# Start-up of a fused transformer kernel: loads in another order, a clearing and a transposition at other steps, fewer clock-raising products

## The chip, the cores and the metric

The kernel runs on one core of a Trainium2 chip. A core has five engines with instruction streams of their own: TensorE (PE in the profile), VectorE (DVE), ScalarE (ACT), GpSimd (POOL) and SyncE (SP, which here only issues transfers). They meet through semaphores. The metric is device time in microseconds (us); of the kernel before, three runs gave 206.4, 205.76 and 205.12 us, with a median of 205.76 us.

## The reference

Two transformer blocks run one after the other over 16 sequences of 64 tokens with 128 channels and 16 heads of 8 channels. All arithmetic is fp32.

```
block 0: x += attn(rope(adaln(x, cond)))         # self-attention
         x += attn(rope(adaln(x, cond)), ctx)    # cross-attention, rope on ctx keys
         x += gelu(adaln(x, cond) @ w1 + b1) @ w2 + b2
block 1: shift_a, scale_a, gate_a, shift_m, scale_m, gate_m = silu(cond) @ W_mod + b_mod
         x += gate_a * (attn(modulate(ln(x))) @ W_proj + b_proj)
         x += cross attention with ln(x) and ln(ctx)
         x += gate_m * mlp(modulate(ln(x)))
adaln(x, cond): gamma, beta = cond @ w.T + b;  ln(x) * (1 + gamma) + beta
```

`adaln` needs two things before the first projection can run: the normalised rows of x, and scale and shift, which are products of the condition with a weight.

## The kernel before, in words

The 16 sequences go through in 8 pairs; a pair is one tile of 128 tokens. Six sublayers (SELF0, CROSS0, FFN0, SELF1, CROSS1, FFN1) times 8 pairs make 48 items, numbered g. All engines run the same loop over steps t from -2 on, written out by hand, with items at fixed lags: item g has its statistics taken at step g-2, its deviation inverted and its rows normalised at g-1, is turned (transposed) and modulated at g, projected at g+1, gets its scores at g+2, and so on to g+6. There is no scheduler: each engine executes in the order written and waits on semaphores.

What happens at the start, by names:

- SP issues the big loads in program order: `x[:, 0:1]` (pair 0), the weights of the first modulation (`ln_w`), then the parts of `w` in `W_PARTS`, with the rest of x (pairs 1 to 7, semaphore `x`) behind part 0, and `ctxT` and the rest of `ln_w` behind part 1, then `wmod` and `ctx`. ACT issues a second queue of small loads: `condT`, `vec`, `const` (identity, rope tables, head masks), `few`, `sel`, `row`, `bias_rep`.
- DVE's `statistics(g)` takes mean and variance of x, POOL's `invert_deviation(g)` raises the variance to the power -1/2 (`rstd`), and DVE's `normalise(g)` writes `z` (items 0 and 1; items 2 to 15 are written by ACT, in `scale_and_shift`). DVE's `set_modulation(0, 1)` at step 0, ahead of `normalise(1)`, adds the biases to the products that PE made in `modulation(0, 2)`.
- POOL's `clear_context_values` zeroes `ctx_VM` (128 partitions x 2304 elements) and then sets its denominators to one. The next writer of that tile is ACT's `place_context_values(0)` at step 1.
- PE's `turn_input(g)` transposes `z` into the single tile `T_ps` and waits for `z_ready` of that item and for `xn_ready` of the item before it. ACT's `modulate(g)` reads `T_ps` and writes `xnT`. PE's `project(g - 1)` comes behind `turn_input(g)` in its stream, and behind it, at steps 1 and 2, `project_context`.
- PE's `raise_clock(n)` issues n products of 128x512 of a constant tile `warm` whose result nobody reads. Three stand ahead of the loop and two behind `modulation(0, 2)`.

Of the kernel before, what the change touches and what calls it, by code (L numbers as in the profile page):

```python
# [27 lines left out]
B, S, D = 16, 64, 128  # L28
# [18 lines left out]
W_COLS = {}  # L47


def _w_columns():  # L50
    at = 0
    for name, n in (("q0", 128), ("k0", 128), ("qs0", 128), ("ks0", 128), ("v0", 128), ("o0", 128),
# [9 lines left out]

W_N = _w_columns()

W_PARTS = [(0, W_COLS["o0"][1]), (W_COLS["q1"][0], W_COLS["o1"][1]), (W_COLS["w1_2"][0], W_COLS["w2_2"][1]),
           (W_COLS["q3"][0], W_COLS["o3"][1]), (W_COLS["q4"][0], W_COLS["o4"][1]),
           (W_COLS["w1_5"][0], W_COLS["w2_5"][1])]

# [9 lines left out]
R_FB2, R_BP, R_BC, R_MB2, R_GA, R_GM, R_N = 0, 128, 256, 384, 512, 640, 768  # L78
# [65 lines left out]
def build(nc, x_d, ctx_d, ctxT_d, condT_d, w_d, lnw_d, wmod_d, vec_d, row_d, const_d, few_d, out_d):  # L144
    with ExitStack() as stack:
# [18 lines left out]
        const = sb("const", [128, C_N])  # L164
        few = sb("few", [16, F_N])
# [121 lines left out]
        def valid(g):  # L287
            return 0 <= g < N_ITEMS
# [53 lines left out]
        @block.sync  # L342
        def _(sp):
            x_v = x_d.rearrange("(p t) d -> t p d", p=PAIRS)
            sp.dma_start(x[:, 0:1], x_v[:, 0:1]).then_inc(loaded["x0"], 16)
            sp.dma_start(ln_w[:, 0:2 * D], lnw_d[:, 0:2 * D]).then_inc(loaded["lnw0"], 16)
            for n in range(len(W_PARTS)):
                a, b = W_PARTS[n]
                sp.dma_start(w[:, a:b], w_d[:, a:b]).then_inc(w_loaded[n], 16)
                if n == 0:  # L350
                    sp.dma_start(x[:, 1:PAIRS], x_v[:, 1:PAIRS]).then_inc(loaded["x"], 16)
                if n == 1:
                    sp.dma_start(ctxT[:], ctxT_d).then_inc(loaded["ctxT"], 16)
                    sp.dma_start(ln_w[:, 2 * D:6 * D], lnw_d[:, 2 * D:6 * D]).then_inc(loaded["lnw"], 16)
            sp.dma_start(wmod[:], wmod_d).then_inc(loaded["mod"], 16)
            sp.dma_start(ctx[:], ctx_d.rearrange("(p t) d -> t p d", p=PAIRS)).then_inc(loaded["ctx"], 16)
            for a in range(len(ATTN_ITEMS)):

                sp.wait_ge(mx_ready, 2 * a + 2)
                wait(sp, st_done, a - 1)  # L360
                if a == 0:
                    sp.wait_ge(flat_cleared, 1)
                sp.dma_start(flat[0:4, a % 2].bitcast(F32).rearrange("p (j q) -> p j q", q=32),
                             mx[:, a % 2].bitcast(F32)).then_inc(flat_ready[a % 2], 16)
            out_v = out_d.rearrange("(p t) d -> p t d", p=PAIRS)
            for p in range(PAIRS):

                sp.wait_ge(x_ready, (len(KINDS) - 1) * PAIRS + p + 1)
                sp.dma_start(out_v[p], x[:, p, :]).then_inc(stored, 16)
            sp.wait_ge(stored, 16 * PAIRS)  # L370

        @block.gpsimd
        def _(pool):
# [68 lines left out]
            for t in steps():  # L442
                if attn(t - 2):
                    spread_q(t - 2)
                if valid(t + 1):
                    invert_deviation(t + 1)
                if t == -1:
                    clear_context_values()
                if valid(t - 2) and kind(t - 2) in BIASES:
                    add_bias(t - 2)  # L450

        @block.scalar
        def _(act):
            act.dma_start(condT[:], condT_d).then_inc(loaded["vec"], 16)
            act.dma_start(vec[:], vec_d).then_inc(loaded["vec"], 16)
            act.dma_start(const[:], const_d).then_inc(loaded["const"], 16)
            act.dma_start(few[:], few_d).then_inc(loaded["few"], 16)
            act.wait_ge(sel_cleared, 1)
            act.dma_start(sel[0:4].rearrange("p b c -> p (b c)"), few_d[0:4, F_SEL:F_SEL + 256]).then_inc(loaded["sel"], 16)
            act.dma_start(row[:], row_d).then_inc(loaded["row"], 16)  # L460
            act.dma_start(bias_rep[:].rearrange("p n d -> p (n d)"),
                          row_d[0:1, R_FB2:R_FB2 + 4 * D].broadcast_to([128, 4 * D])).then_inc(loaded["bias"], 16)
            act.wait_ge(loaded["vec"], 32)
            nc.scalar.activation(silu_e[:], condT[:], ACT.Exp, scale=-1.0).then_inc(silu_exp, 1)

# [353 lines left out]
        def _(pe):  # L819
# [46 lines left out]
            def turn_input(g):  # L866

                wait(pe, z_ready, norms_before(g) + 1 + (kind(g) == CROSS1))

                wait(pe, xn_ready, g)  # L870
                n = 1 + (kind(g) == CROSS1)
                for i in range(n):
                    mm = nc.tensor.transpose(T_ps[:, 128 * i:128 * i + 128], z[:, g % 2, i], ident)  # L873
                mm.then_inc(t_done, 1)
# [150 lines left out]
            def raise_clock(n):  # L1025

                for _ in range(n):
                    matmul(ST_ps[:, 1536:2048], warm[:, 0:128], warm[:])

            pe.wait_ge(warm_set, 1)  # L1030
            raise_clock(3)
            for t in steps():
                if attn(t - 4):
                    take_maxima(t - 4)
                if valid(t):
                    if t == 0:
                        pe.wait_ge(loaded["const"], 16)
                    turn_input(t)
                if attn(t - 6):
                    block_output(t - 6)  # L1040
# [9 lines left out]
                    first_product(t - 2)  # L1050
                if t == -1:
                    modulation(0, 2)
                    raise_clock(2)
                if t in (1, 2):
                    project_context(t - 1)
                if t == 3:
# [79 lines left out]
```

## Time and profile before

| | us |
|---|---|
| median of three runs (lowest, highest) | 205.76 (205.12, 206.4) |
| profiled execution, its own time | 204.38 |
| its span, first to last instruction | 202.6 |
| outside the span (204.38 - 202.6) | 1.78 |
| PE busy | 185.9 |
| DVE busy | 153.7 |
| ACT busy | 127.6 |
| POOL busy | 124.2 |

Busy times are over the whole span. The timeline gives start and duration of each instruction or merged run of them; an fp32 product appears as two records, so three products of the constant tile are `x6`. The column PEclk gives the share of TensorE's full clock that was granted: 1.00 is 2.4 GHz and 0.50 is 1.2 GHz. The column prints 1.00 from the first microsecond on, although the first products take longer than later ones of the same shape, so that at the start the pace of the products is the better witness. The profiled execution lies 1.38 us below the median of the runs.

### The profile page before, as it was taken

The numbers are of one execution on the slowest core, as the hardware profiler recorded it, in microseconds if no ns is written. First come the engines' busy times: TensorE is split into PE (matmuls) and PEld (weight loads), VectorE is DVE, ScalarE is ACT, GpSimd is POOL, SyncE is SP. The second block draws the span as 40 slices with busy tenths as digits, with TensorE's granted clock in tenths as the row PEclk, the third lists the DMA queues.
The fourth block names the chain that finished last, engine by engine and source line by source line (L and its number), as shares of the span: only waits on it lengthen the run. The fifth ranks groups of instructions, "written<-read, shape, count | busy, mean of one in ns | idle before, by whom it ended". The sixth has DMA issues, their size and how long they took to land.

```text
span 202.6 us, 6026 instructions
## 1 busy us (share of the span) xinstructions
PE 185.9 (92%) x2038; PEld 135.8 (67%) x2038; DVE 153.7 (76%) x494; ACT 127.6 (63%) x373; POOL 124.2 (61%) x197
## 2 busy tenths in 40 slices
PE   7799699999999998989999899999999999886994
PEld 3386467665765765769789476665776767675994
DVE  6477987889998999663565887999999988953533
ACT  2256576666466445388568877777656777469861
POOL 6467375556776775313045987888888866725520
PEclk9999999999999999996999999999999999999999
DMA  5995000000000000000000000000000000000001
GB/s 146 338 400 151 5 5 2 5 5 5 5 2 8 2 5 2 5 5 3 0 0 0 5 2 6 3 6 3 5 2 6 2 8 2 5 2 5 27 27 55
DMA packets 7512, 6.41 MB, mean 32 GB/s; under 512 B 2853, under 2 KB 6185, under 8 KB 7482
## 3 DMA queue, kind: packets, MB, share of 16 engines
q1 hardware_dynamic: 6864, 5.51, 9.0%
q10 hardware_dynamic: 618, 0.52, 0.8%
q8 instruction: 17, 0.28, 0.6%
q14 instruction: 13, 0.11, 0.2%
HBM read 5.23 MB, written 0.52 MB: 28 GB/s over the span
## 4 chain that ended last, share of the span: by engine, by line
PE 58%; DVE 17%; issue 9%; ACT 8%; DMA 5%; SPq 1%; DVEq 0%; ACTq 0%
PE ST_ps L821 17%; PE O_ps L821 14%; PE QK_ps L821 10%; PE ST_ps L955 7%; PE VY_ps L821 5%; DVE mk L731 3%; ACT P L555 3%; DMA x<-in_x 3%; DMA flat<-mx 2%; PE O_ps L983 2%; PE T_ps L873 2%; DVE turned L712 2%; ACT xnT L498 2%; DVE stats L681 2%; DVE o L763 1%
## 5 line engine op out<-in xcount | busy, mean ns | idle before, releaser
L399 POOL TENSOR_TENSOR QM<-qkT,const 128x512 f32<-128x512 f32 x64 | 65.5, 1044 | 34.3 <-DVE qkT L723 13.9
L555 ACT ACTIVATE P<-ST_ps 128x1024 f32<-128x1024 f32 x32 | 32.8, 1025 | 47.4 <-PE ST_ps L955 47.4
L408 POOL TENSOR_TENSOR rstd<-var,minus_half 128x1 f32<-128x1 f32 x56 | 30.9, 558 | 31.5 <-DVE var L687 31.5
L731 DVE TRANSPOSE_TENSOR_REDUCE mk<-ST_ps 128x32 f32<-128x1024 f32 x32 | 40.0, 1250 | 3.0 <-PE ST_ps L821 3.0
L821 PEld LDWEIGHTS O_ps<-VM,P 128*64 128x64 f32 x768 | 24.4, 138 | 19.4 <-issue 19.4
L821 PE MATMUL QK_ps<-xnT,w 128*128 128x128 f32 x224 | 33.7, 286 | 0.7 <-ACT hT L577 0.7
L498 ACT ACTIVATE xnT<-T_ps,mod_shift,mod_scale 128x64 f32<-128x64 f32 x80 | 28.2, 412 | 5.3 <-DVE mod_shift L614 3.8
L821 PEld LDWEIGHTS QK_ps<-xnT,w 128*128 128x128 f32 x224 | 28.9, 196 | 1.8 <-issue 1.0
L821 PE MATMUL O_ps<-VM,P 128*64 128x18 f32 x768 | 26.7, 212 | 1.2 <-ACT oT L565 1.2
L821 PE MATMUL ST_ps<-QM,qkT 64*64 64x512 f32 x192 | 26.3, 615 | 0.7 <-ACT P L555 0.7
L955 PE MATMUL ST_ps<-flat,negsel 128*128 128x512 f32 x64 | 23.5, 448 | 3.3 <-DMA flat<-mx 3.3
L699 DVE TENSOR_SCALAR z<-x,mv,rstd 128x128 f32<-128x128 f32 x34 | 14.6, 428 | 2.5 <-POOL rstd L408 2.2
L873 PE MATMUL T_ps<-const,z 128*128 128x128 f32 x56 | 14.6, 284 | 1.9 <-ACT xnT L498 1.9
L681 DVE BATCH_NORM_STATS2 stats<-x 128x6 f32<-128x128 f32 x48 | 13.7, 285 | 2.1 <-DMA x<-in_x 2.1
L741 DVE TENSOR_TENSOR mx<-mk 32x32 fp32r<-32x32 f32 x64 | 13.1, 205 | 2.0
L533 ACT ACTIVATE VM<-QK_ps 64x64 f32<-64x64 f32 x64 | 14.3, 223 | 0.6
L955 PEld LDWEIGHTS ST_ps<-flat,negsel 128*128 128x128 f32 x64 | 9.5, 188 | 5.2 <-DMA flat<-mx 4.4
L983 PE MATMUL O_ps<-const,o 128*128 128x128 f32 x32 | 10.2, 318 | 2.8 <-DVE o L763 2.5
L821 PE MATMUL VY_ps<-w,oT 128*128 128x128 f32 x64 | 12.7, 280 | 0.0
L780 DVE TENSOR_TENSOR x<-x,VY_ps 128x128 f32<-128x128 f32 x28 | 8.0, 287 | 5.9 <-PE VY_ps L821 5.3
L873 PEld LDWEIGHTS T_ps<-const,z 128*128 128x128 f32 x56 | 7.9, 141 | 6.8 <-DVE z L699 2.7
L821 PEld LDWEIGHTS O_ps<-ctx_VM,P 128*64 128x64 f32 x256 | 8.2, 138 | 6.3 <-issue 6.3
(91 smaller groups left out, 312.0 us busy)
## 6 DMA issues: line engine op xcount, KB each, us to landing
w<-in_w SPq DMA_DIRECT2D x2, 512.0 KB, 9.3
w<-in_w SPq DMA_DIRECT2D x2, 384.0 KB, 5.3
ctxT<-in_ctxT SPq DMA_DIRECT2D x1, 512.0 KB, 7.9
w<-in_w SPq DMA_DIRECT2D x2, 256.0 KB, 8.8
ctx<-in_ctx SPq DMA_DIRECT2D x1, 512.0 KB, 11.5
flat<-mx SPq DMA_DIRECT2D x32, 8.0 KB
out_x<-x SPq DMA_DIRECT2D x8, 64.0 KB, 1.6
x<-in_x SPq DMA_DIRECT2D x1, 448.0 KB, 6.1
```

The lines of the kernel that those rows point to most:

```text
L399: nc.gpsimd.tensor_tensor(QM[:, a % 3, b], q, hp_mask, ALU.mult).then_inc(qm_ready, 1)
L408: nc.gpsimd.tensor_tensor(rstd[:, g % 2, i:i + 1], var[:, g % 2, i:i + 1], minus_half[:], ALU.pow).then_inc(rstd_done, 1)
L498: i = nc.scalar.activation(xnT[:, g % 3, 0, b], T_ps[:, S * b:S * b + S], ACT.Identity, scale=mod_scale[:, k, 2 * p + b:2 * p + b + 1], bi ...
L533: i = nc.scalar.activation(VM[at:at + 64, m % 4, b, :, VC * h2:VC * h2 + HD], value_tile(g)[64 * b:64 * b + 64, 64 * h2:64 * h2 + 64].rear ...
L555: nc.scalar.activation(P[:, a % 2].rearrange("p b h s -> p (b h s)"), ST_ps[:, 1024 * (a % 2):1024 * (a % 2) + 1024], ACT.Exp, scale=SCALE ...
L681: nc.vector.bn_stats(stats[:, g % 2, i], src[:, p]).then_inc(stats_done, 1)
L699: nc.vector.tensor_scalar(z[:, g % 2, i], src[:, p], mv[:, g % 2, i, 0:1], rstd[:, g % 2, i:i + 1], ALU.subtract, ALU.mult).then_inc(z_rea ...
L731: nc.vector.tensor_reduce(mk[:, a % 2], ST_ps[:, 1024 * (a % 2):1024 * (a % 2) + 1024].rearrange("p (j q) -> p q j", q=32), AX.X, ALU.max, ...
L821: return nc.tensor.matmul(out, lhsT, rhs, start=first, stop=last)
L873: mm = nc.tensor.transpose(T_ps[:, 128 * i:128 * i + 128], z[:, g % 2, i], ident)
L955: i = nc.tensor.matmul(ST_ps[:, at:at + 512], negsel[:, b], flat[:, a % 2], start=False, stop=True, skip_group_check=True)
L983: nc.tensor.transpose(O_ps[:, 384:512], o[:, a % 2], ident).then_inc(o_turned, 1)
```

## The change: what it does

1. Part 0 of the weights ends with `v0` instead of `o0` (640 columns of 128 x fp32 instead of 768); `o0` moves to part 1, behind the rest of x.
2. ACT's queue begins with `const`, then `condT` and `vec`. `few` and `bias_rep` leave it; SP issues them behind `wmod` and ahead of `ctx`.
3. POOL clears `ctx_VM` at step 0 instead of step -1, behind `invert_deviation(1)` instead of `invert_deviation(0)`.
4. PE turns item 0 at step -1, ahead of `modulation(0, 2)`, instead of at step 0.
5. PE issues two products of the constant tile ahead of the loop instead of three, and one behind `modulation(0, 2)` instead of two.

```diff
--- before.py
+++ after.py
@@ -62,7 +62,7 @@
 
 W_N = _w_columns()
 
-W_PARTS = [(0, W_COLS["o0"][1]), (W_COLS["q1"][0], W_COLS["o1"][1]), (W_COLS["w1_2"][0], W_COLS["w2_2"][1]),
+W_PARTS = [(0, W_COLS["v0"][1]), (W_COLS["o0"][0], W_COLS["o1"][1]), (W_COLS["w1_2"][0], W_COLS["w2_2"][1]),
            (W_COLS["q3"][0], W_COLS["o3"][1]), (W_COLS["q4"][0], W_COLS["o4"][1]),
            (W_COLS["w1_5"][0], W_COLS["w2_5"][1])]
 
@@ -353,6 +353,9 @@
                     sp.dma_start(ctxT[:], ctxT_d).then_inc(loaded["ctxT"], 16)
                     sp.dma_start(ln_w[:, 2 * D:6 * D], lnw_d[:, 2 * D:6 * D]).then_inc(loaded["lnw"], 16)
             sp.dma_start(wmod[:], wmod_d).then_inc(loaded["mod"], 16)
+            sp.dma_start(few[:], few_d).then_inc(loaded["few"], 16)
+            sp.dma_start(bias_rep[:].rearrange("p n d -> p (n d)"),
+                         row_d[0:1, R_FB2:R_FB2 + 4 * D].broadcast_to([128, 4 * D])).then_inc(loaded["bias"], 16)
             sp.dma_start(ctx[:], ctx_d.rearrange("(p t) d -> t p d", p=PAIRS)).then_inc(loaded["ctx"], 16)
             for a in range(len(ATTN_ITEMS)):
 
@@ -444,22 +447,19 @@
                     spread_q(t - 2)
                 if valid(t + 1):
                     invert_deviation(t + 1)
-                if t == -1:
+                if t == 0:
                     clear_context_values()
                 if valid(t - 2) and kind(t - 2) in BIASES:
                     add_bias(t - 2)
 
         @block.scalar
         def _(act):
+            act.dma_start(const[:], const_d).then_inc(loaded["const"], 16)
             act.dma_start(condT[:], condT_d).then_inc(loaded["vec"], 16)
             act.dma_start(vec[:], vec_d).then_inc(loaded["vec"], 16)
-            act.dma_start(const[:], const_d).then_inc(loaded["const"], 16)
-            act.dma_start(few[:], few_d).then_inc(loaded["few"], 16)
             act.wait_ge(sel_cleared, 1)
             act.dma_start(sel[0:4].rearrange("p b c -> p (b c)"), few_d[0:4, F_SEL:F_SEL + 256]).then_inc(loaded["sel"], 16)
             act.dma_start(row[:], row_d).then_inc(loaded["row"], 16)
-            act.dma_start(bias_rep[:].rearrange("p n d -> p (n d)"),
-                          row_d[0:1, R_FB2:R_FB2 + 4 * D].broadcast_to([128, 4 * D])).then_inc(loaded["bias"], 16)
             act.wait_ge(loaded["vec"], 32)
             nc.scalar.activation(silu_e[:], condT[:], ACT.Exp, scale=-1.0).then_inc(silu_exp, 1)
 
@@ -1028,13 +1028,14 @@
                     matmul(ST_ps[:, 1536:2048], warm[:, 0:128], warm[:])
 
             pe.wait_ge(warm_set, 1)
-            raise_clock(3)
+            raise_clock(2)
             for t in steps():
                 if attn(t - 4):
                     take_maxima(t - 4)
-                if valid(t):
-                    if t == 0:
-                        pe.wait_ge(loaded["const"], 16)
+                if t == -1:
+                    pe.wait_ge(loaded["const"], 16)
+                    turn_input(0)
+                if valid(t) and t > 0:
                     turn_input(t)
                 if attn(t - 6):
                     block_output(t - 6)
@@ -1050,7 +1051,7 @@
                     first_product(t - 2)
                 if t == -1:
                     modulation(0, 2)
-                    raise_clock(2)
+                    raise_clock(1)
                 if t in (1, 2):
                     project_context(t - 1)
                 if t == 3:
```

The start of TensorE's stream; `ST_ps<-warm` are the unread products, `T_ps<-const,z` the transpositions of items 0 and 1, `VY_ps<-condT,ln_w` the modulation, `QK_ps<-xnT,w` the projection of item 0:

```order
-L821 MATMUL ST_ps<-warm 128x512 x3
+L821 MATMUL ST_ps<-warm 128x512 x2
+L873 MATMUL T_ps<-const,z 128x128
 L821 MATMUL VY_ps<-condT,ln_w 128x16 x2
-L821 MATMUL ST_ps<-warm 128x512 x2
-L873 MATMUL T_ps<-const,z 128x128 x2
+L821 MATMUL ST_ps<-warm 128x512
+L873 MATMUL T_ps<-const,z 128x128
 L821 MATMUL QK_ps<-xnT,w 128x128 x4
```

The transposition of item 0 moved ahead of the modulation; that of item 1 stays directly ahead of the projection of item 0, with one unread product fewer before it.

GpSimd's stream at the start, in the kernel before; `rstd` is `invert_deviation`, `ctx_VM` the clearing:

```order
6 L375 MEMSET VM 128x1152
7 L376 MEMSET minus_half 128x1
8 L381 MEMSET VM 64x4x8 x4
9 L408 ISA
10 L408 TENSOR_TENSOR rstd<-var,minus_half 128x1
11 L434 MEMSET ctx_VM 128x2304
12 L439 MEMSET ctx_VM 64x8x8 x4
13 L408 TENSOR_TENSOR rstd<-var,minus_half 128x1 x2
14 L412 TENSOR_SCALAR shift<-mv,rstd 128x1
15 L399 TENSOR_TENSOR QM<-qkT,const 128x512 x2
```

And in the changed kernel:

```order
6 L378 MEMSET VM 128x1152
7 L379 MEMSET minus_half 128x1
8 L384 MEMSET VM 64x4x8 x4
9 L411 ISA
10 L411 TENSOR_TENSOR rstd<-var,minus_half 128x1 x2
11 L437 MEMSET ctx_VM 128x2304
12 L442 MEMSET ctx_VM 64x8x8 x4
13 L411 TENSOR_TENSOR rstd<-var,minus_half 128x1
14 L415 TENSOR_SCALAR shift<-mv,rstd 128x1
15 L402 TENSOR_TENSOR QM<-qkT,const 128x512 x2
```

The clearing stood directly behind the inverse deviation of item 0; it now stands directly behind that of item 1 and ahead of that of item 2.

## Rows read from the trace of the kernel before

**Rows 1.** The page's first part: busy us (share of the span) xinstructions.
```profile
PE 185.9 (92%) x2038; PEld 135.8 (67%) x2038; DVE 153.7 (76%) x494; ACT 127.6 (63%) x373; POOL 124.2 (61%) x197
```

**Rows 2.** The chain that ended last, in order of time: start us, us, what.
```profile
2.10 6.08 DMA x<-in_x
8.20 0.30 DVE stats L681
...
9.06 0.15 DVE mod_shift L614
...
9.31 0.71 ACT xnT L498 x2
...
10.15 0.30 PE T_ps L873
10.45 1.00 PE QK_ps L821 x8
...
15.51 2.95 PE ST_ps L821 x12
18.48 1.30 DVE ctx_t L656 x2
```

**Rows 3.** Timeline of POOL, 0 to 24: start us, us, engine, line, instruction.
```profile
3.50 0.56 POOL L408 TENSOR_TENSOR rstd<-var,minus_half 128x1 f32<-128x1 f32 x1 [1.02 <-DVE var L687]
4.00 2.03 POOL L434 MEMSET ctx_VM<- 128x2304 f32 x1
6.09 0.82 POOL L439 MEMSET ctx_VM<- 64x64 f32 x4
9.04 0.56 POOL L408 TENSOR_TENSOR rstd<-var,minus_half 128x1 f32<-128x1 f32 x1 [2.13 <-DVE var L687]
...
12.86 2.05 POOL L399 TENSOR_TENSOR QM<-qkT,const 128x512 f32<-128x512 f32 x2 [1.22 <-DVE qkT L723]
```

**Rows 4.** Timeline of DVE in the same stretch, the two normalisations.
```profile
4.09 2.01 DVE L699 TENSOR_SCALAR z<-x,mv,rstd 128x128 f32<-128x128 f32 x1 [0.74 <-POOL rstd L408]
...
9.63 0.34 DVE L699 TENSOR_SCALAR z<-x,mv,rstd 128x128 f32<-128x128 f32 x1 [0.42 <-POOL rstd L408]
```

**Rows 5.** Line 699 over the whole span: count, duration ns min/median/max, first and last start.
```profile
L699 DVE TENSOR_SCALAR z<-x,mv,rstd x34: 328/342/2014, 4.1 to 189.7; 128x128 f32<-128x128 f32 x34
```

**Rows 6.** Issues by line: out<-in, count, KB each, median us to landing.
```profile
x<-in_x SPq DMA_DIRECT2D x1, 448.0 KB, 6.1
...
const<-in_const ACTq DMA_DIRECT2D x1, 132.0 KB, 4.2
...
few<-in_few ACTq DMA_DIRECT2D x1, 88.0 KB, 5.8
...
vec<-in_vec ACTq DMA_DIRECT2D x1, 13.0 KB, 2.8
```

**Rows 7.** Windows: stretch, us, busy of each engine, PEclk, DMA share, GB/s.
```profile
4.00:6.00 2.00, 2.00 (x4) 0.80 (x3) 1.91 (x1) 1.48 (x2) 2.00 (x2) 1.00 1.06 351
6.00:8.00 2.00, 2.00 (x9) 1.11 (x8) 0.11 (x1) 0.00 (x0) 0.74 (x5) 1.00 1.16 261
```

**Rows 8.** Timeline of PE from 1 to 24, its first rows.
```profile
1.44 5.05 PE L821 MATMUL ST_ps<-warm 128*128 128x512 f32 x6 [1.44 <-DVE warm L782]
6.33 0.51 PE L821 MATMUL VY_ps<-condT,ln_w 128*128 128x16 f32 x4
6.70 1.96 PE L821 MATMUL ST_ps<-warm 128*128 128x512 f32 x4
8.50 0.27 PE L873 MATMUL T_ps<-const,z 128*128 128x128 f32 x1
10.15 0.30 PE L873 MATMUL T_ps<-const,z 128*128 128x128 f32 x1 [1.38 <-ACT xnT L498]
```

**Rows 9.** Windows around a gap and around the only recorded fall of the clock.
```profile
22.00:24.00 2.00, 0.57 (x6) 0.47 (x5) 1.86 (x8) 0.89 (x4) 0.65 (x1) 1.00 0.03 4
...
87.85:91.26 3.41, 2.37 (x40) 1.79 (x39) 2.22 (x12) 3.38 (x10) 0.97 (x2) 1.00 0.01 2
91.26:94.68 3.42, 3.30 (x15) 3.33 (x16) 0.97 (x6) 2.99 (x12) 0.97 (x2) 0.50 0.02 5
```

## The prediction

> **What bounds the kernel now.** I read the page's busy shares first, then the chain of waits in order of time, then the timelines of each engine up to 24 us, since the change touches nothing behind that. PE is busy 185.9 us of 202.6 [rows 1], and behind step 3 the work repeats with fixed lags between the same engines, so that no edit here alters the pace of the rest. What the change can do is shift the moment from which PE runs without a gap. The reader is to see in the chain [rows 2] that this moment hangs on one load. The rest of x, issued at 2.10 us, lands 6.08 us later. Statistics of item 1 start at 8.20, the modulation is set by 9.21 (9.06 and 0.15 of mod_shift), ACT modulates item 0 from 9.31 to 10.02, and PE turns item 1 at 10.15. From 10.15 PE works without a gap to 18.46, and DVE, then everything else, hangs on that work. So a delay of the turn of item 1 is a delay of the end, nearly one for one: there is no slack in those 8.3 us, and none is visible behind them that a few microseconds at the start would use up.
>
> Before that load lands, PE and POOL are ahead of need. The first transposition stands at 8.50 and ends at 8.77 [rows 8], but ACT cannot use it before mod_shift is done. So item 0 is not what is late.
>
> **The change part by part.**
>
> *Loads.* Of what is sent ahead of the rest of x, 64 KB (128 of 768 columns, 512 bytes on each of 128 partitions) now go behind it, and the 88 KB of few [rows 6] leave the second queue in the very time in which x is carried. const, 132 KB, starts about 0.9 us sooner, so that it is through before x begins instead of sharing the engines with it. From 4 to 8 us the transfers moved 351 and then 261 GB/s [rows 7]. 152 KB at 351 is 0.4 us; all 284 KB at 261 is 1.1 us. I take 0.8 us, between the two, as const moves out only in part. The new places of few and bias_rep cost nothing: SP issues them at about 7 us, the flat transfers that SP carries next are not wanted before 22 us, and few and bias_rep are not read before steps 18 and 21. vec now comes third on its queue; with its 2.8 us to landing [rows 6] and an issue 0.5 us later it lands near 4.5 us, well ahead of the modulation's use. o0 is first read at step 6.
>
> *Early turn of item 0.* It needs const and z of item 0, both there before 5 us, and PE is then free. It gains nothing, for the reason above: ACT waits for mod_shift. It costs nothing either.
>
> *The clearing one step later.* This is the part that decides. In the trace, the memset of ctx_VM starts at 4.00, in the wake of the first rstd (which ends at 4.06), and runs 2.03 us [rows 3]. The normalisation of item 0 starts at 4.09 and takes 2.01 us, ending at 6.10, 0.07 behind the memset [rows 4]; that of item 1, with POOL idle beside it, takes 0.34, and 0.342 is the median of all 34, with 2.014 as the largest [rows 5]. The memset holds up the normalisation. Today this is free, since item 0 waits for x and the modulation anyway. In the changed stream the memset stands directly behind the rstd of item 1, and the normalisation of item 1 waits for that same rstd. The same three instructions meet in the same order, now on the path. Item 1's normalisation then takes 2.01 instead of 0.34. It ends at 9.63 + 2.01 = 11.64 (less the gain of the loads) instead of 9.97. The turn of item 1 follows about 0.15 later at 11.79 instead of 10.15, where it waited for ACT: **+1.64 us**. The projection of item 0 is queued behind this turn on PE, the context's projection behind that. The four small memsets (0.82 us [rows 3]) end before the rstd of item 2 is wanted: its statistics wait behind the held normalisation. The QM work, at 12.86 today, moves back with the projection and stays behind them.
>
> The Trainium skill, SBUF — State Buffer, section Who interferes with whom, says that GpSimd and a VectorE instruction in a two-port mode share one pair of ports as an exclusive lock, and that the later one is fully blocked until the first has finished. Taken strictly, the held normalisation would need 2.03 - 0.09 + 0.34 = 2.28 us and the sum would be 0.27 us higher. The row shows 2.01, so the sum goes by the row.
>
> *The unread products.* Today PE has three products in 5.05 us from 1.44, 0.84 a record, and later two in 1.96 us, 0.49 a record [rows 8]: the clock stood at 1.2 GHz first and at 2.4 behind. PE then rests 1.38 us, from 8.77 to 10.15, and works at full clock afterwards. In the changed kernel two products end near 4.9 us. The turn and the modulation take it to about 5.9, and one product, two records of 0.49 to 0.84, to 6.9 to 7.5. Then PE has nothing until the turn of item 1 at 11.79 - 0.8 = 11.0. The gap is 3.5 to 4.1 us, against 1.38. No gap of this length is in the trace before. From 22 to 24 PE is busy 0.57 of 2 us, so it rests at least 1.43, and the clock does not fall [rows 9]. The only recorded fall, at 91.26, followed a stretch with PE busy 2.37 of 3.41 us, much more work than this gap would leave, and then 3.42 us ran at 0.50 [rows 9]. So I expect the clock to be at 1.2 GHz when PE resumes. What it costs: work at half clock takes twice its time, so a low stretch of T loses T/2, as all of it lies in the 8.3 us without slack. The fall at 91.26 lasted 3.42 us, half is 1.7. At the start the clock stayed low from 1.44 to about 6.3, 4.9 us, half is 2.4. If it does not fall, it costs 0; nothing speaks for a gain. I take 1.9 us, nearer to the fall inside the kernel.
>
> **The sum.** -0.8 + 1.64 + 1.9 = +2.7 us. Against the profiled execution (204.38: the span of 202.6 and 1.78 around it) this is 207.1. That execution lies 1.38 below the median, so against the median of 205.76 it is **208.5 us**. By the bounds this case goes from 1.64 - 1.1 + 1.7 = +2.2 to 1.64 - 0.4 + 2.4 = +3.6, 208.0 to 209.4.
>
> **The rivals.**
>
> *A: the normalisation is held, but the clock does not fall, or only for a moment.* Sum: 1.64 - 0.8 = +0.8, 206.6 us. For it: two gaps of about 1.4 us passed without a fall, and three microseconds of work stand ahead of the gap. Against it: the gap is more than twice as long. Chance 0.19.
>
> *B: the normalisation of item 1 gets through first, and the memset waits.* That is the side on which the change is not slower. Place: the 0.09 us between memset and normalisation at 4.00 and 4.09 [rows 3, 4]. It decides if the normalisation starts before the memset, that is if it gains 0.09 us on it. Then item 1 is ready at 9.97 - 0.8, the gap on PE is 2.3 us at most, and the sum is -0.8: 205.0 us. Here the early turn and the loads would do what their order allows. For it: the margin is small. Against it: DVE and POOL hear of the same event, and the memset needs no semaphore at all. The same section of the Trainium skill says that whoever starts first gets the ports, which is this rival's condition in one sentence; in the trace the memset started first. Chance 0.16.
>
> *C: the loads bring nothing.* x still stands behind 320 KB of w, and the stretch from 6 to 8 us ran at only 261 GB/s for a reason that these rows do not show. With +0.2 at most from the order and the forecast's other terms at their upper bounds the sum is 1.64 + 2.4 - 0.2 = +3.8, 209.6 us. Chance 0.05.
>
> **How the numbers follow.** The forecast has the rest, 0.60. The predicted time is 208.5, its own range 208.0 to 209.4, and the spread of the runs (0.6 us either way) is to be added. The range of 8 in 10 takes in the forecast, rival A and the upper part of B: 205.3 to 209.7. A measurement here tells about 1% from no change, 2.06 us, so slower begins at 207.8 and faster ends at 203.7. Slower holds nearly all of the forecast and C, less what noise and a late gain of the loads take from it: 0.58. Within 1% are A, B and that remainder: 0.37. Faster, 0.05, would need B with the loads gaining twice what I give them.
>
> **What would show it.** The changed kernel's timeline should have statistics of item 1 near 7.4 (loads: right between 7.1 and 7.8), item 0 turned near 5, the normalisation of item 1 at 2.0 us beside the memset of ctx_VM, the turn of item 1 near 11.0, and a stretch of 3 to 5 us behind it with PEclk 0.50 or the projection's records (0.28 us at full clock) near 0.42. A normalisation of 0.34 makes step 3 wrong and B right; PEclk 1.00 from 11 us on makes A right. The whole is wrong if delays at 11 us have vanished at 60 us, which would mean slack that the chain did not show.

## The result

The changed kernel takes 208.53 us (median of 14 runs, 206.85 to 209.43) against 205.71 us of the kernel before (14 runs, 203.64 to 207.81). The ratio is 1.0129, with a 95% interval of 1.0092 to 1.0167: slower by 2.7 us. The forecast was 208.5 us. A ratio leaves out every run that took over 1.5% more than the fastest of its kernel. The profiled execution took 208.71 us, with a span of 206.1. Its time is near the median, but its mean granted clock, 0.975, is the lowest: seven of the other 13 runs had 0.983, two 0.982 and four 0.992. As the sections below show, the sum came out, but one of its causes was put in the wrong place and the gain of the loads was too large.

The page of the changed kernel, its first two parts. The second shows 40 slices of 5.15 us:

```profile
PE 186.4 (90%) x2034; PEld 136.2 (66%) x2034; DVE 153.5 (74%) x494; ACT 127.3 (62%) x373; POOL 123.5 (60%) x197
...
PEclk9959999999999999997999999999999999999999
```

PE is busy for about as long as before [rows 1], though it has two unread products fewer; the 3.5 us more of span are rest and low clock at the start. The third slice, 10.3 to 15.5 us, has the granted clock at half, where the kernel before had full clock. The fall near 95 us is the one that the kernel before had at 91 [rows 9].

The chain of waits of the changed kernel, in order of time (start us, us, what), answers to [rows 2]:

```profile
2.12 5.87 DMA x<-in_x
...
8.01 0.31 DVE stats L681
...
8.79 0.56 POOL rstd L411
...
9.38 2.03 DVE z L699
...
11.45 0.47 PE T_ps L873
11.92 1.71 PE QK_ps L821 x8
...
19.11 2.95 PE ST_ps L821 x12
...
22.08 1.30 DVE ctx_t L656 x2
```

A normalisation of 2.03 us stands in the chain, where the kernel before had mod_shift and ACT's modulation. The turn of item 1 comes at 11.45 instead of 10.15, 1.30 us later. The eight records of the projection behind it take 1.71 us on the chain instead of 1.00. At DVE's ctx_t the delay is 22.08 - 18.48 = 3.60 us, so 2.30 were added between 11.45 and 22. It stays from there on: the maxima of one item (mk, line 731) start at 50.55 in the one kernel and at 54.14 in the other, 3.59 apart, and the spans differ by 3.5.

The timelines of POOL and DVE in the changed kernel (start us, us, engine, line, instruction) answer to [rows 3, 4]:

```profile
4.63 0.35 DVE L699 TENSOR_SCALAR z<-x,mv,rstd 128x128 f32<-128x128 f32 x1 [0.74 <-POOL rstd L411]
...
8.79 0.55 POOL L411 TENSOR_TENSOR rstd<-var,minus_half 128x1 f32<-128x1 f32 x1 [4.19 <-DVE var L687]
...
9.29 2.02 POOL L437 MEMSET ctx_VM<- 128x2304 f32 x1
9.38 2.02 DVE L699 TENSOR_SCALAR z<-x,mv,rstd 128x128 f32<-128x128 f32 x1 [0.36 <-POOL rstd L411]
```

The hold has moved from item 0, now 0.35 us, to item 1, now 2.02, and memset and normalisation start 0.09 us apart as before.

The timeline of PE in the changed kernel, and windows of it (stretch, us, busy of PE, PEld, DVE, ACT, POOL, PEclk, DMA share, GB/s):

```profile
5.13 0.45 PE L873 MATMUL T_ps<-const,z 128*128 128x128 f32 x1
6.94 0.59 PE L821 MATMUL VY_ps<-condT,ln_w 128*128 128x16 f32 x4 [1.36 <-DMA vec<-in_vec]
7.38 1.10 PE L821 MATMUL ST_ps<-warm 128*128 128x512 f32 x2
11.45 0.47 PE L873 MATMUL T_ps<-const,z 128*128 128x128 f32 x1 [2.97 <-DVE z L699]
```

```profile
6.14:9.55 3.41, 1.54 (x6) 0.74 (x6) 1.11 (x6) 0.64 (x3) 0.76 (x2) 1.00 1.04 390
9.55:16.38 6.83, 4.93 (x14) 3.42 (x15) 3.83 (x9) 2.54 (x9) 4.63 (x9) 0.50 1.05 367
16.38:18.00 1.62, 1.62 (x13) 1.36 (x12) 0.97 (x2) 0.02 (x1) 1.47 (x3) 1.00 1.02 245
```

The clock stands at 1.2 GHz (0.50) from 9.55 to 16.38, and PE works in 4.93 us of it. It fell before PE had anything late to do: 1.1 us after the last unread product, at a moment when even the kernel before was resting (8.77 to 10.15). The first row shows what stood ahead of the fall: PE busy for 1.54 of 3.41 us. That raises the question of the experiments, for the prediction had put the fall on the rest that the held normalisation makes.

The issues of the changed kernel (KB each, median us to landing) answer to [rows 6]:

```profile
x<-in_x SPq DMA_DIRECT2D x1, 448.0 KB, 5.9
...
w<-in_w SPq DMA_DIRECT2D x1, 320.0 KB, 4.9
...
const<-in_const ACTq DMA_DIRECT2D x1, 132.0 KB, 2.6
...
vec<-in_vec ACTq DMA_DIRECT2D x1, 13.0 KB, 5.1
```

const lands 1.6 us faster than before, but the rest of x gains only 0.2 us, and vec loses 2.3. For vec PE rests 1.36 us ahead of the modulation.

### The profile page after: what moved, and what is told of

Same layout as the page of the kernel before. It is cut to its first block, busy times and chain, and to the rows that moved or that the text cites. A ratio compares the mean times of both kernels' runs of the same rounds, so it can differ in the third digit from the quotient of the medians.

```text
span 206.1 us, 6017 instructions
## 1 busy us (share of the span) xinstructions
PE 186.4 (90%) x2034; PEld 136.2 (66%) x2034; DVE 153.5 (74%) x494; ACT 127.3 (62%) x373; POOL 123.5 (60%) x197
## 2 busy tenths in 40 slices
DMA packets 7511, 6.39 MB, mean 31 GB/s; under 512 B 2853, under 2 KB 6185, under 8 KB 7482
## 3 DMA queue, kind: packets, MB, share of 16 engines
HBM read 5.23 MB, written 0.52 MB: 28 GB/s over the span
## 4 chain that ended last, share of the span: by engine, by line
PE 59%; DVE 18%; issue 9%; ACT 8%; DMA 5%; SPq 1%; POOL 0%; DVEq 0%; ACTq 0%
PE ST_ps L821 17%; PE O_ps L821 14%; PE QK_ps L821 10%; PE ST_ps L955 7%; PE VY_ps L821 5%; DVE mk L731 3%; ACT P L555 3%; DMA x<-in_x 3%; DMA flat<-mx 2%; DVE z L699 2%; PE T_ps L873 2%; PE O_ps L983 2%; DVE turned L712 2%; DVE stats L681 2%; ACT xnT L498 2%
## 5 line engine op out<-in xcount | busy, mean ns | idle before, releaser
L411 POOL TENSOR_TENSOR rstd<-var,minus_half 128x1 f32<-128x1 f32 x56 | 30.4, 548 | 33.1 <-DVE var L687 33.0
L821 PE MATMUL QK_ps<-xnT,w 128*128 128x128 f32 x224 | 34.5, 291 | 0.7 <-ACT hT L577 0.7
L821 PEld LDWEIGHTS QK_ps<-xnT,w 128*128 128x128 f32 x224 | 29.7, 201 | 1.8 <-issue 1.1
L681 DVE BATCH_NORM_STATS2 stats<-x 128x6 f32<-128x128 f32 x48 | 15.2, 316 | 3.5 <-DMA x<-in_x 3.5
L712 DVE TENSOR_TENSOR turned<-QK_ps,const 128x512 f32<-128x512 f32 (+1 forms) x16 | 8.9, 557 | 5.3 <-PE QK_ps L821 4.5
```

The costliest lines, as they stand in the source:

```text
L411: nc.gpsimd.tensor_tensor(rstd[:, g % 2, i:i + 1], var[:, g % 2, i:i + 1], minus_half[:], ALU.pow).then_inc(rstd_done, 1)
L681: nc.vector.bn_stats(stats[:, g % 2, i], src[:, p]).then_inc(stats_done, 1)
L821: return nc.tensor.matmul(out, lhsT, rhs, start=first, stop=last)
```

## The experiments

Each kernel was timed against the kernel before on the same chip. The medians of the kernel before were 205.18 us beside experiments 1, 2, 3 and 5; 205.30 beside a_five_products, a_wait_five, b_loads and n_early_x; and 205.87 beside b_late_fewer, a_split_five, n_five_products and n_fill_gap. So kernels are compared by their ratios to it; a ratio of 0.01 is 2.05 us. Two things are told apart first: the hold of the normalisation, and the number of unread products.

**1. The changed kernel without the hold.**

```diff
-                if t == 0:
-                    clear_context_values()
+                if t == -1:
+                    pool.wait_ge(z_ready, 1)
+                    clear_context_values()
```

> The changed kernel, with the clearing of the context's values moved from behind the second inverse deviation to step -1, behind a wait for the normalised rows of item 0, so that it meets no normalisation. Theory (the memset holds the normalisation of item 1, and the gap that this makes on TensorE brings the clock down): the normalisation of item 1 takes 0.34 us instead of 2.02, item 1 is turned near 9.95 instead of 11.45 us, TensorE rests about 1.5 us instead of 3, the clock stays up, and the time falls by 3 to 4 us to 204.7 to 205.6. Rival 1 (the clock falls because there are fewer products, whatever the gap): the normalisation is 0.34, but the granted clock is still 0.50 from about 9.5 us on, and the time falls by 1.3 only, to about 207.2. Rival 2 (the delay comes from the loads): no difference to the changed kernel, 208.5.

Measured: 207.31 us (12 runs), ratio 1.0099 (1.0060 to 1.0138). That is less than the changed kernel by 0.6 us, within the intervals. The normalisation and the turn did what the theory said, the clock did what rival 1 said. DVE and PE of this kernel, and its windows:

```profile
9.52 0.34 DVE L700 TENSOR_SCALAR z<-x,mv,rstd 128x128 f32<-128x128 f32 x1 [0.42 <-POOL rstd L411]
```

```profile
7.33 1.10 PE L822 MATMUL ST_ps<-warm 128*128 128x512 f32 x2
10.03 0.45 PE L874 MATMUL T_ps<-const,z 128*128 128x128 f32 x1 [1.60 <-ACT xnT L499]
10.27 1.94 PE L822 MATMUL QK_ps<-xnT,w 128*128 128x128 f32 x8
```

```profile
4.95:8.36 3.41, 1.85 (x8) 0.88 (x7) 0.28 (x1) 0.22 (x1) 2.73 (x5) 1.00 1.07 375
8.36:15.19 6.83, 5.23 (x16) 3.64 (x16) 3.19 (x14) 2.98 (x10) 2.95 (x5) 0.50 1.04 389
```

The rest before the turn is 1.60 us, hardly longer than the 1.38 of the kernel before [rows 8], and yet the clock falls for 6.83 us. It falls at 8.36, in the last product, and the longest rest ahead of it was the 1.56 us in which PE waited for vec. So the fall does not need the hold. It does not come in every run either: two of the 12 had a mean clock of 1.00, and they took 205.56 and 205.62 us.

**2. The kernel before with fewer products, and nothing else.**

```diff
-            raise_clock(3)
+            raise_clock(2)
...
-                    raise_clock(2)
+                    raise_clock(1)
```

> The kernel before with one part of the change alone: two unread products ahead of the loop instead of three, one behind the modulation instead of two. Theory: the gap is what brings the clock down; here TensorE rests from about 7 us to the turn of item 0 near 8.5 and again to 10.15, two rests of 1.4 us, and the clock holds: 205.7. Rival (the number of products decides): the granted clock is 0.50 somewhere between 9 and 16 us and the time is 207.5 to 208.

Measured: 207.53 us (6 runs), ratio 1.0119 (1.0075 to 1.0163). The rival is right. PE of this kernel, and its windows:

```profile
5.29 1.10 PE L821 MATMUL ST_ps<-warm 128*128 128x512 f32 x2
6.39 0.30 PE L873 MATMUL T_ps<-const,z 128*128 128x128 f32 x1
10.22 0.45 PE L873 MATMUL T_ps<-const,z 128*128 128x128 f32 x1 [3.54 <-ACT xnT L498]
10.46 1.97 PE L821 MATMUL QK_ps<-xnT,w 128*128 128x128 f32 x8
```

```profile
4.81:8.23 3.42, 1.88 (x8) 0.78 (x6) 1.43 (x1) 0.68 (x2) 2.06 (x5) 1.00 1.11 312
8.23:15.05 6.82, 4.83 (x14) 3.48 (x15) 3.48 (x14) 2.98 (x10) 2.57 (x5) 0.50 1.04 399
```

The turn of item 1 is as early as in the kernel before, 10.22. I had expected the turn of item 0 at 8.5 us as a stop between two rests. It moved up to 6.39 with the products ahead of it, and one rest of 3.5 us was left. The clock fell at 8.23, when this rest had lasted 1.5 us. Edit 5 alone brings a loss nearly as large as the whole change.

**3. The kernel before with the late clearing, and nothing else.**

```diff
-                if t == -1:
+                if t == 0:
                     clear_context_values()
```

> The kernel before with one part of the change alone: the clearing one step later, behind the second inverse deviation. Loads, turn and the five unread products are as before. Theory: the normalisation of item 1 takes 2.0 us instead of 0.34 and the turn of item 1 comes near 11.8 us instead of 10.15, 1.6 us later; TensorE rests 3 us from 8.8 on. With the clock up in this gap the time is 205.7 + 1.6 = 207.3; if 3 us of rest alone bring it down, 205.7 + 1.6 + 2 = 209.3. Rival (the normalisation gets through before the memset): 205.7.

Measured: 207.28 us (12 runs), ratio 1.0075 (1.0035 to 1.0114). In its profile the normalisation of item 1 takes 2.02 us, item 1 is turned at 11.79, and behind a rest of 3.42 us the clock is low for one stretch:

```profile
11.79 0.36 PE L873 MATMUL T_ps<-const,z 128*128 128x128 f32 x1 [3.42 <-DVE z L699]
```

```profile
11.95:15.36 3.41, 3.41 (x13) 2.82 (x13) 1.50 (x5) 1.62 (x7) 1.40 (x6) 0.50 1.04 399
15.36:18.00 2.64, 2.64 (x17) 1.93 (x16) 1.65 (x5) 0.73 (x3) 2.54 (x4) 1.00 0.99 290
```

In the 3.41 us ahead of that fall, from 8.54 to 11.95, PE was busy for 0.16 us. So in this execution the clock fell behind a long rest too, and was low for half as long. It did not in every run: 3 of the 12 had a mean clock of 1.00, no recorded fall, with a median of 205.34 us; 3 with 0.992 had 207.02, and 4 with 0.983 had 207.69.

**4. The other corners.** The changed kernel with five products again (edit of experiment 2, reversed), held and, with the edit of experiment 1 on top, not held; and the kernel before with both, late clearing and fewer products.

> The changed kernel with the number of unread products of the kernel before, three ahead of the loop and two behind the modulation. The normalisation of item 1 stays held, near 2.0 us. Theory (the held normalisation costs 1.3 to 1.6 us whatever the clock does, and the number of products decides how long the clock is low): a stretch at 0.50 of at most 3.4 us or none, and 206.9 to 207.4. Rival (a rest of 3 us behind the last product brings the clock down as before): 0.50 for 6.8 us as in the changed kernel, 208.5.

> The changed kernel with both suspected costs taken out: five unread products, and the clearing at step -1 behind a wait for item 0's normalised rows. What is left of the change is the order of the loads and the early turn. Theory: the two account for all of the loss, so the time is that of the kernel before less the 0.1 to 0.3 us by which x lands sooner, 205.0. Rival (the order of the loads costs something of its own, by vec that lands at 6.8 instead of 4.0 us and puts off the modulation): 205.8 to 206.5.

> The kernel before with two parts of the change, the clearing one step later and three unread products instead of five; the order of the loads and the turn of item 0 as before. So far fewer products alone measured +1.2% and the late clearing alone +0.75% on this kernel. Theory (both lower the clock in the same stretch, so they add only in part, and the loads and the turn are worth nothing): as the changed kernel, ratio 1.013, 208.2. Rival (they are independent): 1.020, 209.3. Rival (the loads or the turn of the change cost something): below 1.010.

Measured: 205.91 us (12 runs), ratio 1.0029 (0.9993 to 1.0065); 205.05 us (12 runs), 0.9984 (0.9951 to 1.0017); 209.47 us (6 runs), 1.0156 (1.0099 to 1.0212). The first lies below its theory of 206.9 to 207.4, the second meets its theory. In the profile of a_five_products the clock is low for one stretch, as its theory said:

```profile
9.31:12.72 3.41, 1.25 (x11) 1.25 (x12) 2.35 (x4) 1.55 (x5) 3.17 (x7) 1.00 1.04 406
12.72:16.14 3.42, 3.42 (x6) 1.43 (x6) 1.66 (x5) 1.27 (x5) 2.43 (x5) 0.50 1.05 313
```

With 1 for the kernel before, all eight corners as ratios:

| | five products, not held | five, held | fewer, not held | fewer, held |
|---|---|---|---|---|
| loads and turn of the kernel before | 1 | 1.0075 | 1.0119 | 1.0156 |
| loads and turn of the change | 0.9984 | 1.0029 | 1.0099 | 1.0129 |

Read in pairs, fewer products cost 0.0119, 0.0081, 0.0115 and 0.0100, on average 0.0104 or 2.1 us. The hold costs 0.0075, 0.0037, 0.0045 and 0.0030, on average 0.0047 or 1.0 us. Loads and early turn together bring 0.0016, 0.0046, 0.0020 and 0.0027, on average 0.0027 or 0.6 us. Each ratio has an interval of 0.003 to 0.006 either way, so no single pair proves much; what carries is that four pairs of different kernels have the same sign. From the intervals an average of four pairs is good to about 0.003 either way (an estimate). By that the cost of fewer products is clear, that of the hold is clear of nothing, and the gain of loads and turn is not. The kernel with both edits on the old loads lies between its theory (1.013) and its rival (1.020), and its interval takes in both; its six runs spread from 208.03 to 212.1 us.

The granted clock of all runs, and not of the profiled ones alone, says the same. Averaged over the runs of each kernel it is lower with fewer products in each pair: 0.9805 against 0.9909, 0.9693 against 0.9888, 0.9810 against 0.9884, 0.9849 against 0.9897. On average that is 0.0105, or some 4.3 us more of 205 at half clock. Half of it is 2.15 us, an estimate that meets the 2.1 of the ratios. The hold moves this average by 0.002 or less where the products are five, down in one pair and up in the other.

**5. The gap filled.** The changed kernel with `raise_clock(4)` instead of `raise_clock(1)` behind the modulation.

> The changed kernel with four unread products behind the modulation instead of one, which fill TensorE's gap from 8.5 to about 11.0 us. The normalisation of item 1 stays held. Theory: the granted clock stays at 1.00 through the stretch from 9.5 to 16.4 us that ran at 0.50 before, and about 2.3 us of the delay come back while the 1.3 us of the held normalisation stay: 206.2 us. Rival (the low clock costs nothing, other waits would be late anyway): the clock is up, the time stays at 208.5. If the clock is down at the start of the products they take 0.85 us a record, end behind 11.5 and delay the turn of item 1: 208.5 or more.

Measured: 207.25 us (6 runs), ratio 1.0106 (1.0065 to 1.0147). By the ratios this is 0.5 us below the changed kernel, less than the intervals can tell, and it is not at the 206.2 of the theory. The case at the end of the expectation came in part. PE of this kernel:

```profile
6.53 1.01 PE L821 MATMUL VY_ps<-condT,ln_w 128*128 128x16 f32 x4 [1.09 <-DMA vec<-in_vec]
7.38 5.07 PE L821 MATMUL ST_ps<-warm 128*128 128x512 f32 x8
12.28 0.27 PE L873 MATMUL T_ps<-const,z 128*128 128x128 f32 x1
12.39 1.06 PE L821 MATMUL QK_ps<-xnT,w 128*128 128x128 f32 x8
```

With two products ahead of the loop the clock was not up yet at 7.38. The eight records took 5.07 us and pushed the turn to 12.28, 0.83 us later than in the changed kernel. Behind it PE ran at full clock: 1.06 us for the projection. So these products bought the clock with a later turn.

**6. The loads alone.** The kernel before with edits 1 and 2 of the change.

> The kernel before with the loads of the change alone (weights split behind v0, const first on the second queue, few and bias_rep behind wmod). Theory: the rest of x lands near 8.0 instead of 8.2 us; the modulation waits for vec until 6.8 us, the two products behind it and the turn of item 0 end near 9.2, and the turn of item 0 then is as late as the modulation itself: 205.2 to 205.7, no change that can be told. Rival (as predicted before the run, x gains 0.8 us): x lands near 7.4 and the time is 204.6.

Measured: 204.73 us (12 runs), ratio 0.9998 (0.9960 to 1.0036). The median lies near the 204.6 of the rival, but the ratio says no change, and the rival's early x did not come. Statistics of item 1 start at 7.99 against 8.20 [rows 2], and the turn of item 1 at 10.24 against 10.15: the 0.2 us of x are lost again.

```profile
6.85 0.59 PE L821 MATMUL VY_ps<-condT,ln_w 128*128 128x16 f32 x4 [0.61 <-DMA vec<-in_vec]
7.29 1.96 PE L821 MATMUL ST_ps<-warm 128*128 128x512 f32 x4
9.09 0.27 PE L873 MATMUL T_ps<-const,z 128*128 128x128 f32 x1
10.24 0.30 PE L873 MATMUL T_ps<-const,z 128*128 128x128 f32 x1 [0.88 <-ACT xnT L498]
```

PE waits for vec, and the two products behind the modulation then put off the turn of item 0 to 9.09. Here the early turn has a use: in a_wait_five, with the same loads, item 0 is turned at 6.72 and item 1 at 9.85. Of these 0.39 us, 0.10 are an earlier x (statistics at 7.89). The ratios of the two kernels, 0.9984 and 0.9998, do not tell them apart.

**7. The memset in eight pieces.** As a_five_products, with one memset per pair of sequences instead of one for all.

```diff
-                nc.gpsimd.memset(ctx_VM[:], 0.0).then_inc(ctx_zeroed, 1)
+                for p in range(PAIRS):
+                    nc.gpsimd.memset(ctx_VM[:, p], 0.0).then_inc(ctx_zeroed, 1)
```

> The changed kernel with five unread products and the large memset of ctx_VM cut into eight of 288 elements each, at the same place. Theory (the normalisation waits for the memset that runs when it is issued, and gets in between two of them): the normalisation of item 1 takes 0.4 to 0.7 us instead of 2.01, item 1 is turned near 10.1, and the time is that without a hold, 205.1. Rival (once POOL is in the lead, each next memset goes first): 2.0 us or more, 205.9 or more.

Measured: 207.03 us (12 runs), ratio 1.0063 (1.0024 to 1.0102), against 1.0029 with one memset. The rival is right. POOL and DVE of this kernel:

```profile
9.09 2.29 POOL L438 MEMSET ctx_VM<- 128x288 f32 x8
```

```profile
9.17 2.28 DVE L700 TENSOR_SCALAR z<-x,mv,rstd 128x128 f32<-128x128 f32 x1 [0.36 <-POOL rstd L411]
```

The normalisation is held for all eight pieces. What helps is a wait ahead of the clearing, as in experiment 1, not smaller pieces.

**8. A version that beats both.** The rest of x was what item 1 waited for, and ctxT is what PE needs next. The version is built on the kernel before:

```diff
-            sp.dma_start(x[:, 0:1], x_v[:, 0:1]).then_inc(loaded["x0"], 16)
+            sp.dma_start(x[:, 0:2], x_v[:, 0:2]).then_inc(loaded["x0"], 16)
...
-                    sp.dma_start(x[:, 1:PAIRS], x_v[:, 1:PAIRS]).then_inc(loaded["x"], 16)
+                    sp.dma_start(x[:, 2:PAIRS], x_v[:, 2:PAIRS]).then_inc(loaded["x"], 16)
                 if n == 1:
                     sp.dma_start(ctxT[:], ctxT_d).then_inc(loaded["ctxT"], 16)
+                    sp.dma_start(w[:, OA:OB], w_d[:, OA:OB]).then_inc(w_out, 16)
...
-                if t == -1:
+                if t == 0:
+                    pool.wait_ge(z_ready, 2)
                     clear_context_values()
```

OA:OB are o0 and o1, now behind v1; few and bias_rep go behind wmod and item 0 is turned early, as in the change. const stays third on its queue. Three unread products stand ahead of the loop and one behind the modulation, four in all; n_five_products has two behind the modulation, and n_fill_gap is n_early_x with three unread products of 256 columns at step 4.

> A new version on the kernel before: pairs 0 and 1 of x in the first load; the rest of x behind the first weights; o0 and o1 behind the context (q1 to v1 ahead of it), few and bias_rep behind wmod, const third as before; the clearing at step 0 behind a wait for the normalised rows of item 1; item 0 turned ahead of the modulation; three products ahead of the loop and one behind the modulation. Theory (the load of x is what held item 1, and then the context's load is next): item 1 turned near 8.0 instead of 10.15 us, the context's projection waits for its load, near 9.7 instead of starting at 11.5, and the time falls by about 1.8 us to 203.6. Rival 1 (the clock falls since there are fewer products and another rest): 204.5 to 205.5. Rival 2 (the context lands no sooner): 205.2.

> The new version with early x, with five unread products instead of four (two behind the modulation). Theory (its clock does not fall in the first 20 us any more, so that one more product buys nothing, and it ends at 8.5 instead of 7.7 us, behind the point at which item 1 can be turned, 8.1): 204.1 to 204.5. Rival (the runs of the new version with a low clock had their fall here): 203.5.

> The new version with early x, and three more unread products of 256 columns at step 4, between the second modulation and the first correction by the maxima, where TensorE rests 1.7 us for the first flat transfer (20.6 to 22.3) and the granted clock then stood at 0.50 from 22.5 to 25.9. They take about 1.3 us and end before the transfer lands. Theory: the clock stays at 1.00 there, and 1.0 us (what differs between runs of one kernel whose mean clock is one such stretch apart) comes back in the runs that had the fall: median 203.2 to 203.6. Rival (the fall is before that stretch only by chance, or the pace there is set by VectorE): 204.1.

Measured: n_early_x 204.09 us (12 runs), ratio 0.9945 (0.9910 to 0.9980); n_five_products 203.43 us (6 runs), 0.9894 (0.9843 to 0.9944); n_fill_gap 202.79 us (6 runs), 0.9860 (0.9814 to 0.9906). n_early_x missed the 203.6 of its theory and also the 204.5 of its first rival; n_fill_gap came out below the 203.2 of its theory. As several things change at once, the gain is not divided among them. In n_early_x item 1 is turned at 8.08 and the context's projection starts at 9.40 instead of 11.51, as far forward as its theory said. But from 20.6 us PE rests 1.70 us, and the clock falls at 22.52. Windows of n_early_x and its projection behind the fall, then PE of n_fill_gap with three small products in that place:

```profile
19.11:22.52 3.41, 1.72 (x17) 1.23 (x10) 3.21 (x13) 1.75 (x7) 1.15 (x2) 1.00 0.02 2
22.52:25.94 3.42, 3.42 (x17) 2.82 (x20) 2.17 (x4) 1.88 (x5) 1.66 (x3) 0.50 0.03 7
...
23.28 1.92 PE L825 MATMUL QK_ps<-xnT,w 128*128 128x128 f32 x8
```

```profile
20.70 1.54 PE L825 MATMUL T_ps<-warm 128*128 128x256 f32 x6
22.53 0.72 PE L959 MATMUL ST_ps<-flat,negsel 128*128 128x512 f32 x2 [0.28 <-DMA flat<-mx]
...
23.20 1.06 PE L825 MATMUL QK_ps<-xnT,w 128*128 128x128 f32 x8
```

The fill holds up nothing, as PE still rests 0.28 us for the transfer behind it, and the projection takes 1.06 us, where n_early_x has 1.92. Three of the six runs of n_fill_gap had a mean clock of 1.00 and three 0.992; of the 12 of n_early_x, three had 1.00. The profile of n_five_products shows no fall there either, with a rest of 1.67 us and without the fill. So the ratios say that n_fill_gap is faster than n_early_x, but that the fill keeps the clock up is argued and not shown. That five products were better than four by 0.005 speaks for the rival of that run, but the intervals of the two overlap; it is left open.

## Why the prediction was right, and where it was not

The 2.7 us came out as 2.8 by the medians, and slower, by over 1%, was given 0.58; the lower end of the measured interval, 1.0092, is just short of that 1%. That the sum met so well is in part luck, as the steps show:

- *What bounds the start.* Right. The turn of item 1 opens PE's run without gaps, and its delay reached the end in full (3.60 us at 22 us, 3.59 at 54, 3.5 at the end).
- *The held normalisation, +1.64.* The mechanism was right in each number that the trace can show: 2.02 us, 0.09 us behind the memset, the turn 3.44 us behind the start of the statistics instead of 1.95, which makes 1.5. With five products the size holds too, once runs with the same mean clock are compared. For 1.00, 0.992 and 0.983, a_five_products lies 1.8, 1.5 and 1.7 us above a_wait_five, and b_late_clear 1.5, 1.8 and 1.6 us above the kernel before, with two to twelve runs in each group. By the ratios the term is 1.0 us on average over the four pairs, 0.6 less than predicted. It is smallest in the two pairs with fewer products, 0.8 and 0.6 us. Where the clock is low in both kernels, a later start leaves less work in the low stretch (4.93 us of PE in 6.83 against 5.23 in experiment 1). Whether that is all is not settled.
- *The clock, +1.9.* The size came out: 2.3 in the profile, 2.1 from the pairs. Its cause was the step that failed, and the size was met by luck. The prediction had a low stretch of 3.4 to 4.9 us, all of it under work; in the profile it was 6.83 us, and PE rested in 1.9 of them. The prediction took the gap from 7 to 11 us (it was 2.97 us long, from 8.48), made by the held normalisation, as what brings the clock down, and priced rival B, without the hold, at full clock, 205.0 us. Experiment 1 is that case, and it took 207.3. Fewer products alone give +1.2%, with item 1 turned on time. The mistake was to judge by the longest rest alone, instead of by all that PE does before the fall. In the 3.4 us ahead of it PE was busy for 1.54, 1.85 and 1.88 us in the changed kernel and in experiments 1 and 2, and for 0.66 us in b_late_fewer, the fourth kernel with three products.
- *The loads, -0.8.* Over-sized. x came 0.19 us sooner. The first weights, although 64 KB smaller, took 4.9 us to land instead of 4.0; that const now runs beside x0 and ln_w is a likely reason, and was not tested. Nor did the transfers move less in all. From 4 to 6 us they ran at 230 GB/s, against 351 [rows 7], and from 6 to 8 at 375, against 261, which makes 1210 KB against 1224. So what was taken out ahead of x was made up by other bytes. The same windows of the changed kernel:

```profile
4.00:6.00 2.00, 1.57 (x3) 0.18 (x1) 0.35 (x1) 0.29 (x1) 0.56 (x1) 1.00 0.85 230
6.00:8.00 2.00, 1.06 (x6) 0.74 (x6) 0.00 (x0) 0.21 (x1) 0.00 (x0) 1.00 1.07 375
```

  The 0.6 us that loads and turn bring together in the pairs are mostly not x, and experiment 6 gives the loads alone nothing. How they divide is open.
- *vec near 4.5 us.* Wrong: it landed near 6.8. It put off no turn only because item 0 was turned ahead of it. But PE's wait for it, 5.58 to 6.94, reaches into the 3.4 us ahead of the fall; whether that weighs was not tested, and experiment 2 has the fall without it.
- *The early turn, 0.* With the loads of the change it saves up to 0.3 us of the turn of item 1 (experiment 6). On the loads of the kernel before it was not tested alone.
- *Rival A* (held, full clock) was 206.6. Two kernels come near it: a_five_products gave 205.91, and a_split_five, whose profile has full clock throughout the start, 207.03.

By the pairs the sum is 2.1 + 1.0 - 0.6 = 2.5 us against 2.7 from the ratio. The hold was 0.6 too large, the clock term 0.2 too small and the gain of the loads 0.2 too large, or more by experiment 6, and the clock term had its size for another reason than the one given.

## What to carry to other kernels

When work is moved to another step, look at what then starts beside it: a GpSimd memset that nobody waits for stretched a VectorE tensor_scalar from 0.34 to 2 us, and a wait of one semaphore ahead of the memset brought it back to 0.34. Products that nobody reads are part of the schedule: count what TensorE does over the whole stretch ahead of the critical work, and put fillers where it rests anyway and so that they end in time. Judge a load by its landing, not by its place in the queue: the small vec came 2.8 us later behind const, while the version that split off the one pair needed first turned item 1 two microseconds earlier.

## What the runs showed of the hardware

- Eight back-to-back memsets of 288 elements held a tensor_scalar on VectorE for all eight, 2.28 us, not for the one that was running. The Trainium skill, SBUF — State Buffer, section Who interferes with whom, has the later instruction wait until the first finishes; taken for one memset at a time, the hold would have ended with the first piece, 0.2 us after the normalisation's start (an estimate: 2.29 us over eight pieces, started 0.08 us earlier). In every held case the normalisation ended 0.07 to 0.09 us behind the end of the memset, though it takes 0.34 alone.
- Much of the spread between executions of the kernel before goes with TensorE's clock. Of its runs beside b_loads, 6 with a mean clock of 1.00 had a median of 204.19 us, 15 with 0.992 had 204.98, and 5 with 0.983 had 206.14: about 1.0 us for each further low stretch of 3.4 us. In the changed kernel the order does not hold: four runs with 0.992 had a median of 208.73 us, and seven with 0.983 had 207.29. The mean, like the column PEclk, does not show the low clock of the first microseconds; whether that is the reason is open.
- A small transfer third in its queue, 104 bytes on each of 128 partitions, took 5.1 us to land instead of 2.8, while the other queue was moving the first weights and x.
